# The load of a ring buffer issued behind the store instead of ahead of it, in the middle stage of a Fourier block

### Which function is being tuned?

```python
h = jnp.einsum('bnc,hc->bnh', x, w1)
h = jax.nn.relu(_bn(h, bn1_gamma, bn1_beta, bn1_mean, bn1_var))
X = jnp.fft.fft(h, axis=1, norm='ortho')
rd = jnp.diagonal(r)
idg = jnp.diagonal(i)
xr = jax.nn.relu(X.real * rd - X.imag * idg + rb)
xi = jax.nn.relu(X.imag * rd + X.real * idg + ib)
y = jnp.fft.ifft(xr + 1j * xi, axis=1, norm='ortho').real.astype(jnp.float32)
o = jnp.einsum('bnh,ch->bnc', y, w2)
return _bn(o, bn2_gamma, bn2_beta, bn2_mean, bn2_var)
```

### What does the change do?

In the loop of the sync engine, the load of chunk c+3 is issued behind the store of chunk c, where it was issued ahead of the wait for that store. The loads 3 to 31 are moved; loads 0 to 2 stand ahead of the loop as before. Sizes, the ring, the waits and all other engines' programs are the same.

```diff
             for c in range(CHUNKS):
-                if c + RING < CHUNKS:
-                    load(c + RING)
                 sp.wait_ge(s_res, 2 * c + 2)
                 sp.dma_start(scratch[c // NC8][:, c % NC8 * NC8:(c % NC8 + 1) * NC8],
                              res[:, c % 2].rearrange("p a (n c) -> p (a n) c", c=C)).then_inc(s_store[c % 2], 16)
+                if c + RING < CHUNKS:
+                    load(c + RING)
```

### Where does the old version spend its time?

The page is one execution under the profiler, slowest core; times in us unless marked ns, Lnnn a source line. Parts: engine busy times, 40 slices in busy tenths (PEclk is TensorE's granted clock), DMA queues, the critical chain, the costliest instruction groups (busy, mean ns, idle before and its releaser), DMA issues. The chain is left out here.

```text
span 8078.0 us, 104479 instructions
## 1 busy us (share of the span) xinstructions
PE 6283.9 (78%) x18336; PEld 2187.1 (27%) x18336; DVE 6490.2 (80%) x7526; ACT 5245.9 (65%) x10782; POOL 5474.0 (68%) x4408
## 2 busy tenths in 40 slices
PE   6877877677787784688888777788888777888686
PEld 2222222122222221222222212222222112478242
DVE  6999999689999997299999995799999994533636
ACT  6777777577777773467777784667777773222646
POOL 5888888678888883288888894688888881000606
PEclk8888888788888886788999887889888887997788
DMA  3444444244444444487887883777877873246312
GB/s 93 100 99 105 101 95 110 64 110 94 109 103 95 108 101 119 111 182 174 181 181 180 182 188 86 162 176 176 183 178 180 184 173 87 82 153 185 91 52 72
DMA packets 579554, 1051.28 MB, mean 130 GB/s; under 512 B 101319, under 2 KB 136509, under 8 KB 574205
## 3 DMA queue, kind: packets, MB, share of 16 engines
q1 hardware_dynamic: 579260, 1048.34, 55.0%
HBM read 858.55 MB, written 189.54 MB: 130 GB/s over the span
## 5 line engine op out<-in xcount | busy, mean ns | idle before, releaser
L600 POOL TENSOR_TENSOR mamba_prod<-mamba_hs,mamba_BC_rep 128x512 f32<-128x512 f32 x1536 | 1930.3, 1270 | 375.4 <-DVE mamba_hs L552 351.4
L552 DVE TENSOR_TENSOR_SCAN mamba_hs<-mamba_dA,mamba_carry,mamba_dbx 128x512 f32<-128x512 f32 x1152 | 1463.8, 1271 | 0.0
L491 ACT ACTIVATE mamba_dA<-mamba_delta_rep,mamba_a_neg 128x512 f32<-128x512 f32 x1536 | 1090.1, 711 | 121.0 <-DVE mamba_hs L552 119.5
L1552 POOL TENSOR_TENSOR scan_b_prod<-scan_b_hs,scan_b_BC_rep 128x512 f32<-128x512 f32 x768 | 971.6, 1271 | 228.5 <-DVE scan_b_hs L1477 224.0
L1552 POOL TENSOR_TENSOR scan_a_prod<-scan_a_hs,scan_a_BC_rep 128x512 f32<-128x512 f32 x768 | 969.7, 1270 | 205.6 <-DVE scan_a_hs L1477 203.4
L539 DVE TENSOR_TENSOR mamba_dbx<-mamba_u_rep,mamba_BC_rep 128x512 f32<-128x512 f32 x1152 | 789.1, 685 | 302.1 <-PE mamba_u_rep L314 234.7
L282 PE MATMUL mamba_pre<-mamba_h,mamba_w_conv 96*96 96x512 f32 x1024 | 580.5, 707 | 329.8 <-POOL mamba_tails L568 277.0
L1863 POOL TENSOR_TENSOR ffn_sq<-ffn_xm 96x512 f32<-96x512 f32 x64 | 66.2, 1035 | 1032.8 <-DVE ffn_xm L1831 1023.3
L1120 PE MATMUL scan_a_u_rep<-scan_a_du,scan_a_sel 96*128 96x512 f32 x768 | 489.4, 724 | 269.0 <-DVE scan_a_hs L1477 268.9
L1120 PE MATMUL scan_b_u_rep<-scan_b_du,scan_b_sel 96*128 96x512 f32 x768 | 489.7, 724 | 263.9 <-DVE scan_b_hs L1477 263.4
L314 PE MATMUL mamba_u_rep<-mamba_du,mamba_sel 96*128 96x512 f32 x768 | 491.8, 728 | 150.9 <-DVE mamba_hs L552 143.4
(11 more groups left out here) (365 smaller groups left out, 13454.9 us busy)
## 6 DMA issues: line engine op xcount, KB each, us to landing
mamba_BC_rep<-bc_units SPq DMA_DIRECT2D x256, 512.0 KB, 10.3
scan_a_BC_rep<-proj_rows SPq DMA_DIRECT2D x512, 256.0 KB
scan_b_BC_rep<-proj_rows SPq DMA_DIRECT2D x512, 256.0 KB
mamba_delta_rep<-delta_units SPq DMA_DIRECT2D x512, 192.0 KB, 3.6
scan_a_delta_rep<-proj_rows SPq DMA_DIRECT2D x512, 192.0 KB, 3.6
scan_b_delta_rep<-proj_rows SPq DMA_DIRECT2D x512, 192.0 KB, 3.6
proj_rows<-scan_a_dbc SPq DMA_DIRECT2D x128, 224.0 KB, 2.9
proj_rows<-scan_b_dbc SPq DMA_DIRECT2D x128, 224.0 KB, 2.7
```

The lines of the kernel that those rows point to most:

```text
L491: nc.scalar.activation(dA[:, s % RING_A], delta_rep[:, u, s // QUADS], ACT.Exp, scale=a_neg[:, s:s + 1]).then_inc(s_dA, 1)
L552: nc.vector.tensor_tensor_scan(hs[:, s % RING_H], dA[:, s % RING_A], dbx_bank(s)[:], carry[:, bass.ds(at, 1)], op0=ALU.mult, op1=ALU.add). ...
L600: pool.tensor_tensor(prod[:, (G * u + s) % RING_P], hs[:, s % RING_H], BC_rep[:, u, QUADS + s % QUADS], ALU.mult).then_inc(s_prod, 1)
L1552: pool.tensor_tensor(prod[:, (G * k + s) % RING_P], hs[:, (G * k + s) % RING_H], BC_rep[:, k, 2 + s % 2], ALU.mult).then_inc(s_prod, 1)
```

### What were the times without the change?

| | value |
|---|---|
| median of 3 runs | 8104.13 us |
| profiled execution, its own time | 8079.81 us |
| span of the profiled execution | 8078.0 us |
| PE busy, share of the span | 6283.9 us, 78% |
| DVE | 6490.2 us, 80% |
| ACT | 5245.9 us, 65% |
| POOL | 5474.0 us, 68% |
| DMA, mean over the span | 130 GB/s |
| first load issue of the middle Fourier phase | at 7093.91 us |
| its last store issue | at 7379.5 us |
| load of `fmid_src`, 768 KB, issue to landing | 5.1 us median |
| store of `fmid_res`, 384 KB, issue to landing | 2.8 us median |

### What did the forecast say?

The prediction took TensorE to set the pace in the middle Fourier stage, with each moved load making it wait: 2.0 us plus 0.2 us for waking, 29 x 2.2 = 64 us, giving 8166 us, in a range of 8128 to 8198 us.

### Did it help?

The kernel now needs 1.0% more time.

The changed kernel took 8162.88 us in the median of four runs (8155.33 to 8190.33), the kernel before 8097.72 us (8079.81 to 8106.06). The ratio is 1.010 with a 95% interval of 1.008 to 1.0121, so the change makes the kernel slower by 0.8 to 1.2%, which is 65 to 98 us. The two medians by themselves give 1.008, the low end of that interval. All 23 executions of the changed kernel on record, the profiled one among them, have a median of 8176.73 us (8150.47 to 8199.0), which is 79 us more than before and the middle of the interval; so 8162.88 us lies on the low side. The profiled execution of the changed kernel has a span of 8178.8 us, 100.8 us above that of before.

What follows compares the result with a forecast made beforehand.

Steps and rivals of the forecast that it cites:

- closed loop: Middle stage of the Fourier block: 5.27 us of work plus 5.1 us of landing, 10.4 us a chunk against 8.36.
- The wait of 2.0 us for each of 29 loads: Middle Fourier stage: a load lands in 5.1 us, its first reader starts 3.09 us after issue, so TensorE waits 2.0 us.
- 0.2 us for each load to wake TensorE: Middle Fourier stage: an estimated 0.2 us for waking TensorE, added to each moved load's wait, giving 2.2 us for each of 29.
- The granted clock: Middle Fourier stage: periodic idling could lower the clock from 1.00, adding perhaps 20 us; held less likely, one in four.
- The sum: Middle Fourier stage: 29 moved loads x 2.2 us = 64 us; everything behind the stage starts that much later.
- The strongest case against: Middle Fourier stage: load lands within 3.1 us, needing about 250 GB/s; no wait, time near 8100 us; within 0.3% given 0.05.

### Why was the prediction right in direction and near in size, and what it left out?

The main cause of the slower time is that the load lost one chunk of lead. The ring has three slots and the sync engine issues in program order. Before, the load that followed a store was issued 11.45 us ahead of the first matmul that reads it (3.09 us and one round of 8.36 us); with the change that one round is gone. From its issue to the moment at which TensorE could have used it there are now about 3.2 us, and it lands after 5.1 us in the median. TensorE, busy all the time before in the steady stretch of this stage (the middle one of the Fourier block), waited 57.8 us in 29 waits, and the stage took 366.7 us instead of 285.6. With one more slot in the ring and the new order the kernel took 8093.41 us against 8094.98 us and no such wait was left; with the old order and one slot fewer it took 8163.49 us with 55.9 us of such waits, against 8162.88 us in four executions of the changed kernel and 8176.73 us in all 23.

Step by step:

- That TensorE bounds the stage and that the load, until then hidden, becomes part of a closed loop (issue, landing, the matmuls on it, the next issue): right. The forecast loop was 5.27 + 5.1 = 10.4 us a chunk against 8.36; an undisturbed round took 10.44 us.
- The wait of 2.0 us for each of 29 loads, 58 us: right in mechanism, and 57.8 us were measured. That the total agrees so closely is in part luck: a usual wait was 1.8 us, and a few longer ones of up to 3.0 us bring the mean to 1.99.
- 0.2 us for each load to wake TensorE, an estimate: near in size, but no run shows such a term. In a usual round the matmul starts 5.09 us after the issue of the load, no later than the landing time of 5.1 us. What costs is that the matmuls on both sides of a wait no longer overlap, 8.60 us of busy time a round instead of 8.36, 7.0 us in all.
- The granted clock: this was the step that failed. The forecast named a fall of the clock that would add "perhaps 20 us", held it to be the less likely case, one chance in four, and left it out of the sum of 64 us. It happened, and it added 16 us: the granted clock of the steady stretch fell from 1.00 to 0.96 in the mean, through eight short spells with stretches at 0.50, which is the 1.2 GHz level of the two. Filling TensorE's waits with matmuls whose results nobody uses brought the clock back to 1.00 and took 16.7 us off the stage, though TensorE then had 55.4 us more work.
- The sum: the stage grew by 57.8 + 7.0 + 16.3 = 81.1 us in the profiled execution, against 64 us forecast. So the sum was too small by 17 us, about a fifth of the rise. That the forecast of 8166 us lies only 3 us from the median of four executions, 8162.88 us, is partly luck: all 23 have a median of 8176.73 us, a rise of 79 us, which agrees with the stage and with the ratio's interval of 65 to 98 us. (The forecast is also 2 us lower than its own sum, since 64 us on the median of 8104.13 us known then give 8168 us.) How many slow spells the executions without a profile had is not seen.
- The strongest case against, a load that lands within 3.1 us so that no wait appears: it did not occur. The fastest of the changed kernel took 4.9 us.

The page "TensorE: Matmul & The Clock Gate" of the Trainium skill, section "HAM oscillation — how this bites in real kernels", describes a matmul loop whose waits for a DMA make the array fall back to its lower clock, so that the wait is paid a second time in slower matmuls. The trace here agrees in kind: behind a wait of 2.04 us the granted clock was 0.55 over 3.0 us, and about 1 us later again 1.00. The waits in that page's loop are some 3 to 5 us long; here waits of 1.81 to 2.97 us were followed by spells, eight of 29. In size the second payment was the smaller one here, 16 us beside 58 us of waiting, as in the page's own case, 26.7 us beside 76.4.

Of the two things that stand ahead of the load in the changed kernel, the wait for the result and the store, the store was the smaller part. With the load issued behind the wait but ahead of the store, the stage was still 57.5 us longer than before, of the 81.1 us, and the whole at a ratio of 1.0073; the load landed in 5.3 us with the store behind it and in 5.1 us with the store ahead.

### What carries over to other kernels?

In a queue that is issued in order, a load gets the lead of whatever wait stands ahead of it: count the time from that wait's release to the first reader, and compare it with the load's landing time from the trace. Moving a load behind a later chunk's wait can be worth a whole slot of the ring, and a slot of the ring can buy it back. Where a pacing TensorE comes to wait for a DMA in every round, expect matmuls at the lower clock behind some of the waits, here 16 us on top of 58, and look at the granted clock of the stretch for it.

### What I had not expected of the hardware

- Waits of about 2 us, once in 10.4 us, were enough to bring slow spells, but not behind every wait: eight of 29 were followed by one, the shortest of them 1.81 us long, while behind a wait of 2.69 us the matmuls ran at full speed. With the load issued ahead of the store the waits were 1.69 us in the mean, and one spell, behind a wait of 1.89 us, added 1.6 us to the stage. No rule for which wait brings one can be read from these runs.
- A load of 768 KB landed no sooner when it went out ahead of the 384 KB store than when it went out 0.37 us behind it (5.3 and 5.1 us), while the store took 5.8 us behind the load and 2.8 us ahead of it.
